# Another order of the sixteen query tiles in the attention loop of a macaron block

## The edit

The list `ORDER` is another one. Both have `(0, 0), (1, 0), (0, 1)` in front, and batch 0 stands in both at the same places. The position k by place in the pipeline was 0 0 1 7 2 6 3 5 4 4 5 3 6 2 7 1 and is 0 0 1 1 2 7 3 6 4 5 5 4 6 3 7 2.

```diff
-ORDER = ((0, 0), (1, 0), (0, 1), (1, 7), (0, 2), (1, 6), (0, 3), (1, 5),
-         (0, 4), (1, 4), (0, 5), (1, 3), (0, 6), (1, 2), (0, 7), (1, 1))
+ORDER = ((0, 0), (1, 0), (0, 1), (1, 1), (0, 2), (1, 7), (0, 3), (1, 6),
+         (0, 4), (1, 5), (0, 5), (1, 4), (0, 6), (1, 3), (0, 7), (1, 2))
```

## The program it belongs to

```python
c_kv = x @ W_dkv
q_i = (x @ idx_wq).reshape(B_, L_, 4, 64)
k_i = x @ idx_wk
s_i = relu(einsum('bthd,bsd->bths', q_i, k_i))
I = einsum('bths,h->bts', s_i, idx_w)
local = (kpos >= qpos - 64 + 1) & (kpos <= qpos)
I = where(local, inf, I); I = where(kpos > qpos, -inf, I)
_, idx = top_k(I, 96)
key_c = (c_kv @ W_uk)[bi, idx];  value = (c_kv @ W_uv)[bi, idx]
key_r = pope((x @ W_kr)[bi, idx], angles_k)
scores = (einsum('bhld,bhlkd->bhlk', q_c, key_c) + einsum('bhld,blkd->bhlk', q_r, key_r)) * scale
out = einsum('bhlk,bhlkd->bhld', softmax(scores), value)
return out.reshape(B_, L_, 512) @ W_out
```

## Where the time went without the edit

| | |
|---|---|
| median of 3 runs | 1260.68 us (1260.68 to 1262.58) |
| profiled execution, its own time | 1261.6 us |
| its span, granted TensorE clock | 1259.8 us, 0.931 |
| TensorE matmuls busy | 1114.9 us (88%) |
| VectorE busy | 1028.2 us (82%) |
| ScalarE busy | 683.0 us (54%) |
| GpSimd busy | 538.2 us (43%) |
| first index scores added on VectorE | at 380.59 us |
| last output tile of the attention added | at 938.13 us |

### Its profile

One profiled execution on the slowest core, in us unless ns is written; L12 is line 12 of the kernel. 1 busy time (PEld: TensorE's weight loads), 2 busy tenths in 40 slices (PEclk: granted clock), 3 DMA queues, 4 the chain that ended last, 5 costly groups with the idle time before them and its releaser, 6 DMA issues. The chain is left out here.

```text
span 1259.8 us, 26587 instructions
## 1 busy us (share of the span) xinstructions
PE 1114.9 (88%) x8535; PEld 900.5 (71%) x8535; DVE 1028.2 (82%) x2056; ACT 683.0 (54%) x1701; POOL 538.2 (43%) x902
## 2 busy tenths in 40 slices
PE   3899999999765779899899998989867899999997
PEld 3688888888543558677677786877756688888885
DVE  5699999999567797787889988874237799999997
ACT  3455555555483555655556655564655455555554
POOL 2123333232002564655667767476633233343331
PEclk9899999999765689999899999998986899999999
DMA  2567666775122110111111111011001777666773
GB/s 53 108 141 158 150 146 142 155 154 117 44 75 79 38 38 12 42 42 42 36 42 42 42 43 36 15 42 42 8 12 28 152 155 154 147 145 147 156 151 77
DMA packets 90584, 107.38 MB, mean 85 GB/s; under 512 B 58048, under 2 KB 73600, under 8 KB 82304
## 3 DMA queue, kind: packets, MB, share of 16 engines
q1 hardware_dynamic: 90496, 106.23, 37.6%
HBM read 101.59 MB, written 4.60 MB: 84 GB/s over the span
## 5 line engine op out<-in xcount | busy, mean ns | idle before, releaser
L260 ACT ACTIVATE silu_f<-bank 128x512 f32<-128x512 f32 x264 | 157.9, 598 | 245.1 <-PE bank L401 243.8
L192 POOL CAST whi_f<-raw_f 128x256 fp32r<-128x256 f32 (+1 forms) x132 | 75.5, 572 | 358.5 <-issue 270.8
L399 PE MATMUL bank<-xhi_f,whi_f 128*128 128x512 f32 x528 | 211.4, 400 | 1.5 <-issue 1.5
L401 PE MATMUL bank<-xhi_f,wlo_f 128*128 128x512 f32 x528 | 211.2, 400 | 0.0
L400 PE MATMUL bank<-xlo_f,whi_f 128*128 128x512 f32 x528 | 210.1, 398 | 0.0
L348 DVE TENSOR_TENSOR act_f<-gated_f,mask_f 128x512 f32<-128x512 f32 x256 | 182.7, 714 | 30.2 <-DMA mask_f<-mask_dram_f 14.9
L353 DVE TENSOR_TENSOR alo_f<-act_f,ahi_f 128x512 fp32r<-128x512 f32 x264 | 199.2, 755 | 0.4
L338 DVE TENSOR_TENSOR gated_f<-silu_f,bank 128x512 f32<-128x512 f32 x256 | 174.4, 681 | 5.8 <-PE bank L401 2.6
L269 ACT ACTIVATE ahi_f<-act_f 128x512 fp32r<-128x512 f32 x264 | 165.1, 625 | 24.1 <-DVE act_f L348 20.5
L911 DVE TENSOR_SCALAR hot<-idxb,keyno 128x1024 f16<-128x1024 f16 x256 | 148.4, 623 | 0.0
L1043 PE MATMUL bank<-ctab,hot 128*128 128x128 f16 x2048 | 127.2, 221 | 9.4 <-DVE G L953 6.4
(11 more groups left out here) (195 smaller groups left out, 1989.5 us busy)
## 6 DMA issues: line engine op xcount, KB each, us to landing
mask_f<-mask_dram_f SPq DMA_DIRECT2D x128, 512.0 KB, 6.3
idxb<-idx_dram SPq DMA_DIRECT2D x60, 256.0 KB, 3.6
raw_f<-n_ffn_expert_gate_k_dram SPq DMA_DIRECT2D x64, 64.0 KB, 5.7
raw_f<-in_ffn_expert_up_k_dram SPq DMA_DIRECT2D x64, 64.0 KB, 5.5
raw_f<-n_ffn_expert_down_k_dram SPq DMA_DIRECT2D x64, 64.0 KB, 5.1
muq_dram<-qsp SPq DMA_DIRECT2D x4, 512.0 KB, 3.5
muq<-muq_dram SPq DMA_DIRECT2D x16, 128.0 KB, 2.2
cwin<-cpad SPq DMA_DIRECT2D x80, 16.0 KB, 1.8
```

What stands on the lines that cost most here:

```text
L260: act_e.activation(silu[m % 2][:, :], gate_ps[m % 2][:, :], ACT.Silu).then_inc(silu_done, 1)
L399: pe.matmul(out, whi[slot][:, i, :], hi, start=first, stop=False)
L401: return pe.matmul(out, wlo[slot][:, i, :], hi, start=False, stop=last)
```

## On the chip

New time over old: 1.0034, so close to no change.

The changed kernel took 1265.26 us (median of 16 runs, 1262.86 to 1270.11), the kernel before 1262.17 us (median of 16 runs, 1257.37 to 1265.44). The ratio is 1.0034, with a 95% interval of 1.0021 to 1.0048: slower by about 4.3 us (the medians themselves are 3.1 us apart). The profiled executions took 1263.89 us (span 1262.1, granted clock 0.935) and, before, 1261.6 us (span 1259.8, clock 0.931).

What follows compares the result with a forecast made beforehand. VectorE was taken to set most passes, but not all. Later passes add 19.5 us and the last pass but one 1.7 us, about +21 us; early passes save 17 us: +4 us, so 1264.7 us, range 1256 to 1272.

Steps and rivals of the forecast that it cites:

- The sum: Whole kernel: later passes add about 21 us, early passes give back 17 us, so +4 us; slower by over 0.2% 0.59.
- The early passes: Filling passes up to 513.92 us: 3 us saved ahead of 412.98, some 9 us up to 477.92, 5 us after: 17 us.
- this step of the prediction: Ahead of 412.98 us, before pass 0: an estimated 3 us saved.
- its floor for pass 0: Pass 0 without VectorE's work keeps the round trips between TensorE and ScalarE, so 24 to 25 us are left.
- The later passes: Five take a block more of comparison (2.5 us each), five of picking (1.5 us each); with scoring, less waits, 19.5 us.
- The other side: Early passes lose VectorE's load in full, later passes hide more in waits: about 1254 us; faster by over 0.2% 0.2.
- The last tile: In the last pass but one, not VectorE's, two blocks are gathered where one was: 1.7 us more.

## Afterwards

### Why the prediction was right, and where its steps were off

**The main cause.** The new order has the short tile of position 1 in the fourth place of the pipeline and the seven-block tile two places later. (Pass i is the one that attends the tile at place i, counted from 0.) Passes 0 and 1 lost 20.0 us of VectorE's work and pass 2 the gather of seven blocks for that of one, and pass 3 started 18.2 us earlier; nearly every later pass then carried a block more, and they took 20.8 us more. The net is 2.6 us in the two traces and 4.3 us (ratio 1.0034, 1.0021 to 1.0048) over all runs. The loss is a difference in price. From pass 3 on VectorE got 22.0 us of work more, and nearly all of it was paid for. In pass 1 it had lost 12.6 us of work for 5.8 us of time, and ahead of pass 0 3.6 us for nothing; only pass 0 gave back all of its load, 9.1 us for 7.5. Two more runs show the two prices: 24 comparisons added to the changed kernel cost about 6.2 us in filling pass 1 (ratio to the kernel before 1.0083, the changed kernel being at 1.0034) and about 12.6 us when spread over full passes (1.0134).

**The sum.** The forecast was 4 us slower by the terms (1264.7 us, from 1260.68), and 4.3 us were measured by the ratio (the medians are 1265.26 and 1262.17 us). It said that the early passes would give back about 17 us and the later ones take 21 us. The traces show 18.2 and 20.8 us. That the first of the two came out so near is in part luck, as the terms show.

**The early passes, term by term.** Three microseconds were expected ahead of pass 0, because the scoring of the fourth tile gets short. None came: pass 0 started at 413.16 us instead of 412.98, and VectorE waited 6.70 us for TensorE in the place of the scoring. Behind that wait stands GpSimd, as its timeline and TensorE's show for the changed kernel:

```profile
408.10 0.45 POOL L715 TENSOR_TENSOR QN<-tmp 128x128 f32<-128x128 f32 x1
```

```profile
408.61 1.94 PE L1097 MATMUL bank<-ident,QN 128*96 128x128 f32 x8 [4.44 <-POOL QN L715]
```

GpSimd finished rotating the first queries at 408.55 us (408.10 and 0.45), and TensorE, idle for 4.44 us by then, began to transpose them. In the kernel before, GpSimd was through only at 410.09 us, so the change did bring this forward, by 1.5 us. TensorE lost it again. Its transposes of the queries and of the gathered keys, before and then after the change:

```profile
410.15 1.08 PE L1097 MATMUL bank<-ident,QN 128*96 128x128 f32 x8 [1.44 <-POOL QN L715]
411.07 1.04 PE L1067 MATMUL bank<-ident,G 128*64 128x128 f32 x8
```

```profile
410.35 1.91 PE L1067 MATMUL bank<-ident,G 128*64 128x128 f32 x8
```

The queries took 1.94 us instead of 1.08 (the row above) and the keys 1.91 instead of 1.04, 1.7 us more together, at a granted clock of 0.50 instead of 1.00. The long tile's scoring had kept TensorE busy until 408.7 us, just ahead of them; after the change it was nearly idle. So the scoring was hidden behind the chain from GpSimd to TensorE, and this step of the prediction was wrong.

Pass 0 was to give some 4 us and gave 9.1 (28.45 to 19.33 us). The load explains most of that: with the wide scores and picks put back alone, pass 0 took 29.2 us, and its picking ended 7.3 us later. The rest, 2.6 us, goes with TensorE's clock: the granted clock was 1.00 in this pass after the change, 0.64 before and 0.59 with the picks put back. The prediction had no term for the clock, and its floor for pass 0 didn't hold: it took 24 to 25 us as what the round trips of TensorE and ScalarE leave, from the last pass but one, and the pass fell to 19.3 us. Pass 1 gave 5.8 us for 5.5 expected, pass 2 gave 3.4 for 5. The misses of 3 us ahead of pass 0 and of 5 us in it, to the other side, nearly cancelled with that of 1.6 us in pass 2.

**The clock.** These are stretches of 4 us around the start of pass 0 (length, busy time of TensorE's matmuls, its loads, VectorE, ScalarE and GpSimd, the granted clock, the DMA share and GB/s), before:

```profile
409.00:413.00 4.00, 2.64 (x20) 2.21 (x20) 3.41 (x7) 3.46 (x7) 3.88 (x6) 1.00 0.16 37
413.00:417.00 4.00, 1.48 (x12) 1.32 (x12) 3.90 (x7) 3.08 (x8) 0.86 (x2) 1.00 0.01 4
417.00:421.00 4.00, 3.17 (x26) 2.04 (x27) 3.90 (x7) 0.00 (x0) 0.51 (x1) 0.60 0.00 0
```

and after:

```profile
405.00:409.00 4.00, 0.39 (x2) 0.38 (x3) 1.40 (x3) 0.31 (x1) 3.76 (x9) 0.50 0.91 260
409.00:413.00 4.00, 4.00 (x21) 3.59 (x20) 0.00 (x0) 2.46 (x5) 2.19 (x6) 0.50 0.12 33
413.00:417.00 4.00, 2.55 (x27) 2.06 (x26) 3.32 (x14) 3.07 (x8) 0.51 (x1) 0.98 0.01 4
```

In the kernel before, TensorE was busy for 1.48 us of the 4 ahead of the fall, with VectorE in its long picking for 3.90 of them, and the granted clock was then 0.50 from 421 to 437 us, which is the lower of TensorE's two levels, 1.2 GHz. After the change it was 1.00 in every stretch from 417 to 445 us. The Trainium skill says in "TensorE: Matmul & The Clock Gate", part 1, that the throttled state is the default and that activity releases it. The traces agree here in that the lower level goes with or follows stretches in which TensorE had little to do (0.39 of 4.00 us ahead of pass 0 after the change, 1.48 ahead of the fall in the kernel before). Load isn't all that decides it: with short picks pass 0 had a clock of 1.00 in three traces, 0.92 in one and 0.62 in another, over the same instructions.

**The later passes.** The prediction took VectorE for what sets most of them, at 2.5 us for a block of comparisons and 1.5 us for one of picking, less 3 us lost in waits: 19.5 us, and 1.7 us for the last pass but one. With 16 of the comparisons taken out of passes 5, 7, 9 and 11 the kernel fell to a ratio of 0.9991, some 5.4 us below the changed kernel; with 128 gather matmuls taken out of passes 6, 8, 10 and 12 instead it stayed at 1.0055, no faster. So in these passes it was VectorE and not TensorE. The block's price isn't even, though. Passes 5 and 7 gave back 4.8 and 3.8 us for 2.9 and 2.1 us of work, at a clock that was 1.00 instead of 0.87 and 0.91; passes 9 and 11, with TensorE busy for 31 to 32 us of 33 to 34, gave 0.7 and 0.4 us. The sum over the passes was right, with a price of one block of comparisons between 0.4 and 4.8 us where the prediction had 2.5 us for each. It also counted five later passes with a block more of comparison where there are six (24 comparisons left pass 1, four went to each of passes 3, 5, 7, 9, 11 and 13); the sixth, pass 13, in which VectorE is busy for only 9.3 of 34.4 us, grew by 1.6 us. By kind, the six passes with more comparison (five of them with more scoring too) grew by 15.9 us, of which 6.0 in pass 7 alone, and the later passes with more picking and gathering by 3.7 us. The last pass but one grew by 1.2 us (24.33 to 25.48) where 1.7 were expected; in three other traces it took 27.1 us over the same instructions, at a clock of 0.94 instead of 1.00.

**The other side.** The strongest way to a faster kernel had been that the early passes lose VectorE's load in full and the later ones hide more of theirs. Pass 0 did lose all of it, by 9.1 us for 7.5 us of VectorE's work; pass 1 did not, with 5.8 us for 12.6, and its idle time rose from 3.5 to 10.3 us.

**The last tile.** Its extra block was to cost 1.7 us in the last pass but one, where it is gathered. An order with position 1 last again and position 2 in the fourth place gave back 1.6 us in pass 13, where the block is compared, and nothing in pass 14, where it is gathered (25.9 us, at a clock of 0.93 instead of 1.00). It took 5.6 us more in passes 0 and 1, at a granted clock of 0.85 in both, and ended at a ratio of 1.0058 (1.0038 to 1.0078).

**What stays open.** No run took the gather alone back into pass 2, so its 3.4 us are argued from TensorE's busy time (34.58 to 27.32 us) only. How the 10.4 us of idle time of VectorE in that pass before (36.00 less 25.63) shrank to 4.7 us is seen, and not tested. Why pass 7 grew by 6.0 us is known only in part: VectorE had 3.8 us more there (29.02 to 32.81), and the clock went from 1.00 to 0.91. What moves the clock between executions of the same instructions isn't known.

### What to carry to other kernels

When a pipeline's order is changed and the work stays the same, sum the length of each pass and not the load: a block of work costs what the engine that ends the pass makes of it, here nothing ahead of pass 0, all of it in pass 0, less than half in pass 1 and most of it in the full passes. Put load of the busiest engine where it would stand idle, and look first at what the passes with the long wait are really waiting for: the wait ahead of pass 0 went back to GpSimd and to TensorE at its lower clock, and shortening the scoring in front of it brought nothing. The Trainium skill, in "Perfetto Trace Analysis", Optimization Strategy, says that in a kernel whose busiest engine changes over time interleaving those regimes may help; here the new order took such an overlap away, by moving VectorE's longest tile out of the filling passes.

### What the runs showed of the hardware

Small changes of another engine's load went with changes of TensorE's clock that made them larger. Four comparisons less in a pass (2.9 us of VectorE) made pass 5 shorter by 4.8 us, with the granted clock at 1.00 instead of 0.87; in the six traces in which that pass is unchanged it took 39.4 to 39.6 us at 0.87 each time. Other passes differed between executions over the same instructions: pass 0 of the changed kernel took 19.3 us at a clock of 1.00, and the same pass in the kernel with comparisons added only from pass 2 on took 23.7 us at 0.62. The changed kernel's 16 runs spread in the same way: four took 1269.4 to 1270.1 us at mean clocks of 0.928 and 0.929, one 1268.3 us at 0.932, and eleven took 1262.9 to 1266.6 us at 0.932 to 0.937. A difference of 4 us between two of these kernels is thus no larger than one such event. That of the change was read from 16 runs of each kernel and from the passes; the other kernels had 4 to 10 runs each, so there the passes carry more than the ratio.

GpSimd's rotation of the queries ahead of pass 0 took longer beside VectorE's long scoring. Its four multiplications took 2.72 us in the kernel before and 3.12 us with the long scores and picks put back, and 1.75 us in the changed kernel, where VectorE was through with its scoring after 0.6 us of them. The first row is from before the change, the second from after it:

```profile
405.95 2.72 POOL L712 TENSOR_TENSOR tmp<-muq,trig 128x128 f32<-128x128 f32 x4
405.86 1.75 POOL L712 TENSOR_TENSOR tmp<-muq,trig 128x128 f32<-128x128 f32 x4
```

No run tells what the two engines share here.
